# Eight-core attention and ternary feed-forward layer: bias rows on ScalarE's queue, weights in another order on SP's, norm weights spread by a product, another call order

## The chip, the cores and the metric

The kernel runs on the 8 cores of one Trainium2 chip; cores 0 to 3 form one die, 4 to 7 the other. Each core has a TensorE (PE, matmul), a VectorE (DVE), a ScalarE (ACT), a GpSimd (POOL) and a SyncE (SP), which work at once and wait for each other by semaphores. Transfers are issued by SP or ScalarE, each into a queue of its own, and carried by the core's 16 DMA engines. The metric is the time of one execution on the device in microseconds, on the slowest core. Cores work on separate data and do not talk to each other: each has one batch and every second row of it as queries.

## The reference, cut to what matters

```python
q  = (x @ w_q + b_q)                           # 16 heads of 128
kv = (x @ w_down + b_down) @ w_up + b_up       # latent of 64; 4 key heads and 4 value heads
q, k = rmsnorm(q, qn_w), rmsnorm(k, kn_w)      # weight vectors of 128
q, k = rotary(q), rotary(k)
s0  = q[head 0, :64] @ k[head 0, :64].T        # decides which 64 keys each query sees
sel = top_k(causal(s0), 64) | own position
a   = softmax(softcap(q @ k.T) + alibi + mask(sel))
y   = a @ v;  y = y * sigmoid(y @ gate_w + gate_b);  x = layernorm(x + y @ w_o + b_o)
out = layernorm(x + gelu(x @ tern(w1).T + b1) @ tern(w2).T + b2)
```

A core has 512 keys and 256 queries of width 256. `tern` rounds a weight matrix to three values by its mean absolute value.

## The kernel before

Nothing is scheduled by a compiler. Each engine has its program written out as a list of calls (`project(0); project(1); ...`), runs it strictly in that order, and each call waits on semaphores for what it reads and for the buffers it overwrites. So an operation that waits holds back everything behind it on its engine.

The work after the loads goes in *units*: unit 0 is head 0 of the queries, unit 1 the first key head, units 2 and 3 the queries of heads 1 to 3, then for each further key head one key unit and two query units, 13 in all. A unit passes through `project` (PE, into PSUM), `measure` (ACT, sums of squares), `mean_square` and `root` (POOL, the norm's factor), `copy_unit` (ACT), `rotated_sin`, `rotated_cos`, `rotated_sum` (DVE or POOL, the rotation), `unit_scaled`, `turn` (PE, transposed into the layout for scores) and `store_unit` (ACT).

Stages of a core:

- **Front.** Loads; the latent (`latent`, two matmuls, one for each half of `x_down`); the rotation tables on DVE (`table_rows`: cosines and sines from `trig` times the norm weights `nw`); biases. The biases come in as columns (`bias_columns`, 128 partitions), are split on DVE into a high and a low part (`bias_parts`), and are sent by small transfers, 128 pieces of 16 to 64 bytes each, into single rows of on-chip memory: `brow_q` (query biases; in the trace `h_hi_lo<-biases_hi_lo`), two rows of `wB` (key and value biases, `w_up_lo_bias<-biases_hi_lo`) and `brow` (`bias_rows_hi_lo<-biases_hi_lo`). A bias is then added in `project` by one more matmul of a matrix of ones with that row. `project(0)` therefore waits for its weights (`wq_in[0]`) and for both rows of `brow_q` (`brow_in`). `keep_busy(n)` are matmuls of ones whose result nobody reads.
- **Selection.** `selection_scores` and then 16 rounds of `taken` per half on DVE (the 8 largest, then struck out), while PE, ACT and POOL prepare further units. `store_selection` (line 981) is the first operation of it. Then `not_selected`, `own_kept`, `turn_mask` (PE), `distances`, and `biased(s)`, the first head's masked scores.
- **Attention.** Heads 0 to 15: scores, soft cap (ACT), bias (DVE), exponential (ACT), values (PE), gate, output.
- **Feed-forward**, two layer norms, store.

All matmuls are in line 503, a helper; transposes of units in 584, of y in 669. SP's queue before, in this order: two halves of `x_down`; `trig`; `w_up`; then it *waits* until the biases are split, issues two times (`brow_q` row, `wB` row), and goes on with the query weights `x_wq` pieces 1 to 4, constants, the two `brow` rows, `dist`, `gate_w`, `w_o`, `rows`. ScalarE's queue before: `small` (the bias columns and others), the norm weights read once for each of the 128 partitions, and piece 0 of `x_wq` with the transposed queries.

## Time and profile before

| | |
|---|---|
| median of 3 runs | 133.39 us (132.95 to 133.76) |
| profiled execution | 132.6 us |
| its slowest core | core 4, 130.4 us from first to last instruction |
| outside that span | 2.2 us |
| busy shares on core 4 | PE 90%, DVE 70%, ACT 59%, POOL 48% |
| bytes moved on core 4 | 10.81 MB |

The profile is of one execution with a record of each core. A core's span runs from its first to its last instruction. Times inside are microseconds from the start of the span. The granted clock is the share of TensorE's full 2.4 GHz that it was given: 1.00 is 2.4 GHz and 0.50 is 1.2 GHz; those two are the levels. A matmul's end is modelled, so "PE busy" does not prove that PE was at its peak; the time between starts is safer. A group of rows with one line can be many calls, since a helper issues them all.

### The profile page before, as it was taken

Reading aid. Unit: us, or ns where it says so; the run is one execution under the profiler, and the core shown is the slowest. Engines: PE = TensorE matmul, PEld = TensorE weight load, DVE = VectorE, ACT = ScalarE, POOL = GpSimd, SP = SyncE. Lnnn points to the kernel's source line nnn. Section 1 sums busy time; section 2 is a strip of 40 time slices with the busy share of each in tenths; the row PEclk is TensorE's granted clock in tenths of the full one; section 3 lists DMA queues with packets and bytes.
Section 4 is the critical chain, followed back from the end, with each engine's and each line's share of the span. In section 5 each row is a group of like instructions: output and inputs, shape, how many; then the busy total and the mean of one; then the engine's idle time right before and its main releaser. Section 6 shows DMA issues by size and latency. Waiting matters only on the chain.

```text
span 130.4 us, 2295 instructions; the slowest of 8 cores (126.8 to 130.4 us)
## 1 busy us (share of the span) xinstructions
PE 117.8 (90%) x711; PEld 98.8 (76%) x711; DVE 90.8 (70%) x235; ACT 76.3 (59%) x226; POOL 62.3 (48%) x73
## 2 busy tenths in 40 slices
PE   6668599999999888999999999999999999989940
PEld 6236566746759465999988989999999898869930
DVE  5104855099999999999577758692895963469951
ACT  3110633859799649788698758855445642526401
POOL 8300085799999887785399543017114400030020
PEclk9977756999999999999999999999999999999995
DMA  4999999995000000790000000000000000000002
GB/s 90 183 250 291 351 247 324 304 314 204 5 0 3 0 0 0 266 380 3 0 3 3 5 0 0 0 5 0 0 0 0 0 5 0 0 0 0 0 5 80
DMA packets 3899, 10.81 MB, mean 83 GB/s; under 512 B 1328, under 2 KB 1840, under 8 KB 3376
## 3 DMA queue, kind: packets, MB, share of 16 engines
q1 hardware_dynamic: 3456, 9.99, 24.4%
q10 hardware_dynamic: 432, 0.68, 2.6%
q8 instruction: 6, 0.10, 0.3%
q14 instruction: 5, 0.04, 0.1%
HBM read 10.38 MB, written 0.26 MB: 82 GB/s over the span
## 4 chain that ended last, share of the span: by engine, by line
PE 56%; DVE 19%; issue 10%; DMA 9%; SPq 1%; ACT 1%; POOL 1%; POOLq 1%; DVEq 0%
PE psum L503 49%; DVE sel_work L996 7%; DVE top L994 6%; DMA h_hi_lo<-biases_hi_lo 6%; PE psum L584 3%; PE psum L669 3%; DMA bias_columns<-in_small 3%; DVE softcapped L1029 1%; SPq L478 1%; POOL ln_rstd L1219 1%; DVE bn_stats L1101 1%; DVE rotation_terms L436 1%; DVE sel_work L981 1%; POOLq L128 1%; DVE distance L1020 1%
## 5 line engine op out<-in xcount | busy, mean ns | idle before, releaser
L503 PE MATMUL psum<-V_and_twos,probs 128*128 128x129 f32 x192 | 24.2, 276 | 0.0
L503 PEld LDWEIGHTS psum<-V_and_twos,probs 128*128 128x128 f32 x192 | 23.0, 192 | 0.7 <-ACT probs L818 0.4
L448 POOL TENSOR_TENSOR rotated<-rotation_terms 128x512 f32<-128x512 f32 (+2 forms) x12 | 14.6, 1217 | 10.8 <-issue 7.6
L503 PE MATMUL psum<-x_queries_T_and_w_q 128*128 128x512 f32 (+2 forms) x40 | 18.3, 587 | 0.7 <-DMA x_queries_T_and_w_q<-in_x_wq 0.6
L503 PE MATMUL psum<-w_o,y_gated 128*128 128x256 f32 x64 | 16.5, 382 | 0.0
L763 ACT ACTIVATE squares<-psum 128x128 bf16<-128x128 f32 x48 | 12.7, 298 | 6.2 <-PE psum L503 6.2
L1029 DVE SCALAR_TENSOR_TENSOR softcapped<-distance,softcapped 128x640 f32<-128x640 f32 x16 | 13.9, 882 | 1.5 <-ACT softcapped L809 1.5
L1200 POOL TENSOR_TENSOR rstd<-mean_squares,minus_half 128x4 f32<-128x4 f32 (+2 forms) x13 | 14.5, 1114 | 0.7
L1214 POOL TENSOR_SCALAR rope_tables<-x_queries_T_and_w_q,w_half_scale 128x512 f32<-128x512 f32 x4 | 7.0, 1740 | 16.1 <-DVE w_half_scale L1048 11.8
L503 PEld LDWEIGHTS psum<-x_queries_T_and_w_q 128*128 128x128 f32 x40 | 8.0, 224 | 7.0 <-issue 4.6
L503 PE MATMUL psum<-qT_hi_lo,kT_hi_lo 128*128 128x512 f32 (+3 forms) x72 | 12.9, 328 | 0.0
L818 ACT ACTIVATE probs<-softcapped 128x640 f32<-128x640 f32 x16 | 11.6, 736 | 2.0 <-DVE softcapped L1029 1.7
L503 PEld LDWEIGHTS psum<-w_o,y_gated 128*128 128x128 f32 x64 | 11.3, 190 | 1.4 <-DVE y_gated L1092 0.3
L503 PEld LDWEIGHTS psum<-qT_hi_lo,kT_hi_lo 128*128 128x128 f32 x72 | 11.3, 188 | 1.2 <-issue 0.2
L1219 POOL TENSOR_TENSOR ln_rstd<-ln_var,minus_half 128x2 f32<-128x2 f32 x2 | 1.9, 925 | 20.9 <-DVE ln_var L1109 20.9
L503 PEld LDWEIGHTS psum<-ones_square 128*128 128x128 f32 x56 | 9.2, 248 | 2.2 <-DVE ones_square L917 1.0
L763 ACT ACTIVATION_READ_ACCUMULATOR squares<-psum 128x1 f32 x48 | 10.8, 230 | 0.0
L1194 POOL TENSOR_SCALAR mean_squares<-sum_squares 128x4 f32<-128x4 f32 (+2 forms) x13 | 3.1, 239 | 15.1 <-ACT squares L763 14.3
L503 PE MATMUL psum<-ones_square 128*128 128x128 f32 x56 | 9.3, 334 | 1.0 <-DVE ones_square L917 1.0
L503 PE MATMUL psum<-y_T,gate_w 128*128 128x256 f32 x32 | 9.8, 387 | 0.0
L996 DVE MATCH_REPLACE8 sel_work<-top,sel_work 128x256 f32<-128x256 f32 (+1 forms) x16 | 8.6, 542 | 0.0
L994 DVE MAX8 top<-sel_work 128x8 f32<-128x256 f32 (+1 forms) x16 | 8.4, 552 | 0.2
(114 smaller groups left out, 248.6 us busy)
## 6 DMA issues: line engine op xcount, KB each, us to landing
w_o<-in_w_o SPq DMA_DIRECT2D x1, 2048.0 KB, 18.3
x_queries_T_and_w_q<-in_w SPq DMA_DIRECT2D x2, 1024.0 KB, 7.7
x_queries_T_and_w_q<-in_x_wq SPq DMA_DIRECT2D x3, 512.0 KB, 8.6
gate_w<-in_gate_w SPq DMA_DIRECT2D x1, 1024.0 KB, 11.9
x_keys_T_and_w_down<-in_x_down SPq DMA_DIRECT2D x2, 320.0 KB, 4.8
w_up_twice<-in_w_up SPq DMA_DIRECT2D x1, 512.0 KB, 11.5
softcapped<-in_trig SPq DMA_DIRECT2D x1, 384.0 KB, 9.7
x_queries_T_and_w_q<-in_x_wq ACTq DMA_DIRECT2D x1, 384.0 KB, 10.5
```

The costliest lines, as they stand in the source:

```text
L448: ops.tensor_tensor(s, rot[:, i % 2, 0, 0:HD * n], rot[:, i % 2, 1, 0:HD * n], ALU.add).then_inc(added[i], 1)
L503: return pe.matmul(o, lhsT, rhs, start=start, stop=stop, skip_group_check=True)
L584: m = pe.transpose(o, qn[:, i % 2, HD * n:HD * (n + 1)], ident)
L669: m = pe.transpose(yT_ps[:, P * j:P * (j + 1)], yq[:, s % 2, j, :], ident)
L763: m = nc.scalar.activation(sq[:, i % 2, HD * n:HD * (n + 1)], unit_psum(i)[:, HD * n:HD * (n + 1)], ACT.Square, accum_out=ssq[:, i, n:n + 1])
L818: nc.scalar.activation(live(pr[:, s % 2, :]), halves(capped_head(s)), ACT.Exp, scale=SOFTCAP).then_inc(probs_done, 1)
L994: nc.vector.max(top8[:, j, :], v).then_inc(topk_link[j], 1)
L996: nc.vector.match_replace(v, top8[:, j, :], v, TAKEN).then_inc(topk_link[j], 1)
L1029: nc.vector.scalar_tensor_tensor(v, D[:].rearrange("p (k c) -> p k c", c=STEP), -slope(s) / SOFTCAP, v, ALU.mult, ALU.add).then_inc(biased ...
L1200: nc.gpsimd.tensor_tensor(rstd[:, i, 0:n], msq[:, i, 0:n], mhalf[:, 0:n], ALU.pow).then_inc(rstd_done, 1)
L1214: nc.gpsimd.tensor_scalar(below[:, 0, :], wraw[:, i, o], wscale[:, 2 + i:3 + i], None, ALU.is_lt).then_inc(compared, 1)
L1219: nc.gpsimd.tensor_tensor(lnr[:, n, :], lnv[:, n, :], mhalf[:, 0:NQT], ALU.pow).then_inc(lnr_done, 1)
```

## The change

Bias rows go out from ScalarE's queue instead of SP's; ScalarE issues all six before it computes anything but one value (a copy that brings in its function table). The six are ordered `wB`, `wB`, `brow_q`, `brow_q`, `brow`, `brow`. SP no longer waits for the split, and takes piece 0 of `x_wq` as well, ahead of `trig`. `w_up` is loaded in two parts, its first 128 columns early and the rest later. The norm weights are loaded as one row into a corner of the `w_o` buffer, two of the four vectors get their signs there, and `spread_norms` multiplies that row by ones into PSUM bank 6, from where `table_rows` reads it; SP's load of `w_o` waits for that product. Separate semaphores for the cosine and sine terms become one. `turn(1)` waits for the tables, because it writes bank 6. `keep_busy(6)` behind the latent becomes `keep_busy(2)`. The lists of calls of all four computing engines are reordered.

```diff
@@ sync
-            sp.dma_start(trig_in.rearrange("p c n h -> p (c n h)"), trig).then_inc(trig_loaded, 16)
-            sp.dma_start(wup[:], w_up).then_inc(wup_in, 16)
-            sp.wait_ge(bias_split, 1)
-            sp.wait_ge(setup_pool, 3)
-            sp.wait_ge(setup_dve, 2)
-            for part in range(2):
-                sp.dma_start(brow_q[part:part + 1, :].bitcast(F32), bhl[:, part, 0:NQ // P].bitcast(F32)).then_inc(brow_in, 16)
-                sp.dma_start(wB[LATENT + part:LATENT + part + 1, :].bitcast(F32), bhl[:, part, BC:].bitcast(F32)).then_inc(bup_in, 16)
-            for i in range(1, 5):
-                at = slice(KD * TQ + WQ_AT[i], KD * TQ + WQ_AT[i + 1])
+            sp.dma_start(wup[:, 0:HD], w_up[:, 0:HD]).then_inc(wup_in[0], 16)
+            for i in range(5):
+                at = slice(KD * TQ + WQ_AT[i] if i else 0, KD * TQ + WQ_AT[i + 1])
                 sp.dma_start(xwq[:, at], x_wq[:, at]).then_inc(wq_in[i], 16)
+                if i == 0:
+                    sp.dma_start(trig_in.rearrange("p c n h -> p (c n h)"), trig).then_inc(trig_loaded, 16)
                 if i == 1:
                     sp.dma_start(con[:, 0:C_OFFDIAG], table[:, 0:C_OFFDIAG]).then_inc(con_in, 16)
+                    sp.dma_start(wup[:, HD:], w_up[:, HD:]).then_inc(wup_in[1], 16)
...
+            sp.wait_ge(nw_spread, 1)
             sp.dma_start(wo[:], w_o).then_inc(wo_in, 16)
@@ tensor
+            def spread_norms():
+
+                pe.wait_ge(nw_signed, 2)
+                mm(nw, ones[0:1, :], nrow, True, True).then_inc(nw_spread, 1)
...
+                if i == 1:
+                    pe.wait_ge(key_tables, 4)
+                    pe.wait_ge(row_tables, 4)
...
-            keep_busy(6); latent(); keep_busy(6); project(0); project(1); project(2); project(3); keep_busy(4); turn(0)
+            keep_busy(6); latent(0); latent(1); spread_norms(); keep_busy(2); project(0); project(1); project(2); project(3)
@@ scalar
-            act.dma_start(nw, norm_w.partition_broadcast(P)).then_inc(nw_loaded, 16)
-            act.dma_start(xwq[:, 0:KD * TQ + WQ_AT[1]], x_wq[:, 0:KD * TQ + WQ_AT[1]]).then_inc(wq_in[0], 16)
+            act.dma_start(nrow, norm_w.unsqueeze(0)).then_inc(norm_row_in, 16)
+            act.wait_ge(setup_dve, 1)
+            nc.scalar.activation(warm[:], ones[:, 0:1], ACT.Copy)
+            act.wait_ge(bias_split, 1)
+            act.wait_ge(setup_pool, 3)
+            act.wait_ge(setup_dve, 2)
+            for part in range(2):
+                act.dma_start(wB[LATENT + part:LATENT + part + 1, :].bitcast(F32), bhl[:, part, BC:].bitcast(F32)).then_inc(bup_in, 16)
+            for part in range(2):
+                act.dma_start(brow_q[part:part + 1, :].bitcast(F32), bhl[:, part, 0:NQ // P].bitcast(F32)).then_inc(brow_in, 16)
+            for part in range(2):
+                act.dma_start(brow[part:part + 1, :].bitcast(F32), bhl[:, part, NQ // P:BC].bitcast(F32)).then_inc(layer_bias_in, 16)
@@ vector
-            bias_parts(0); bias_parts(1); signs(1); signs(3); table_rows(KEY_COS, 0); table_rows(ROW_COS, 0)
+            signs(1); bias_parts(0); bias_parts(1); signs(3); latent_low(); table_rows(ROW_COS, 0); up_high(); up_low()
...
```

ScalarE's queue and program, the start of its list before (the first three rows are the transfers it issued):

```order
L847 DMA bias_columns<-in_small 128x53
L848 DMA sel_work<-in_norm_w 128x512
L849 DMA x_queries_T_and_w_q<-in_x_wq 128x768
L852 ACT_TABLE_LOAD
L852 ACTIVATE bias_columns<-bias_columns 128x16
L857 ACTIVATE latent_T_hi_lo<-psum,bias_columns 128x512
L865 ACTIVATE w_up_hi_hi<-w_up_twice 128x896
L860 ACTIVATE latent_T_hi_ones<-latent_T_hi_lo 64x512
L763 ACTIVATE squares,sum_squares<-psum 128x128 x12
```

And now:

```order
L847 DMA bias_columns<-in_small 128x53
L848 DMA w_o<-in_norm_w 1x512
L850 ACT_TABLE_LOAD
L850 ACTIVATE gelu_warm<-ones_square 128x1
L855 DMA w_up_lo_bias<-biases_hi_lo 1x128x8 x2
L857 DMA h_hi_lo<-biases_hi_lo 1x128x16 x2
L859 DMA bias_rows_hi_lo<-biases_hi_lo 1x128x4 x2
L867 ACTIVATE latent_T_hi_lo<-psum,bias_columns 128x512
L870 ACTIVATE latent_T_hi_ones<-latent_T_hi_lo 64x512
L764 ACTIVATE squares,sum_squares<-psum 128x128 x6
L875 ACTIVATE w_up_hi_hi<-w_up_twice 128x896
L764 ACTIVATE squares,sum_squares<-psum 128x128 x6
```

The six bias transfers stand ahead of the latent's copy, and the copy of the rest of `w_up` stands behind the first six squares.

SP's queue, the same stretch before and now in one piece of the difference:

```order
 L469 DMA x_keys_T_and_w_down<-in_x_down 128x640 x2
-L470 DMA softcapped<-in_trig 128x768
-L471 DMA w_up_twice<-in_w_up 128x1024
-L477 DMA h_hi_lo<-biases_hi_lo 1x128x16
-L478 DMA w_up_lo_bias<-biases_hi_lo 1x128x8
-L477 DMA h_hi_lo<-biases_hi_lo 1x128x16
-L478 DMA w_up_lo_bias<-biases_hi_lo 1x128x8
-L481 DMA x_queries_T_and_w_q<-in_x_wq 128x768
-L483 DMA constants<-in_table 128x384
-L481 DMA x_queries_T_and_w_q<-in_x_wq 128x1024 x3
```

```order
+L470 DMA w_up_twice<-in_w_up 128x128
+L473 DMA x_queries_T_and_w_q<-in_x_wq 128x768
+L475 DMA softcapped<-in_trig 128x768
+L473 DMA x_queries_T_and_w_q<-in_x_wq 128x768
+L477 DMA constants<-in_table 128x384
+L478 DMA w_up_twice<-in_w_up 128x896
+L473 DMA x_queries_T_and_w_q<-in_x_wq 128x1024 x3
```

The small transfers are gone from SP's queue, and the weights stand in the order in which units need them.

POOL's list around the sum of unit 5, before (the first row of line 448 here is unit 5's sum, the second unit 6's):

```order
L423 TENSOR_TENSOR rotation_terms<-unrotated,rope_tables 128x512
L436 TENSOR_TENSOR rotation_terms<-unrotated,rope_tables 128x8x32
L448 TENSOR_TENSOR rotated<-rotation_terms 128x512
L1194 TENSOR_SCALAR mean_squares<-sum_squares 128x4 x2
L1200 TENSOR_TENSOR rstd<-mean_squares,minus_half 128x4
L1194 TENSOR_SCALAR mean_squares<-sum_squares 128x4
L448 TENSOR_TENSOR rotated<-rotation_terms 128x512
```

And now (the first is unit 6's sum, the second unit 5's):

```order
L437 TENSOR_TENSOR rotation_terms<-unrotated,rope_tables 128x8x32
L448 TENSOR_TENSOR rotated<-rotation_terms 128x512
L1201 TENSOR_SCALAR mean_squares<-sum_squares 128x4 x2
L1207 TENSOR_TENSOR rstd<-mean_squares,minus_half 128x4
L448 TENSOR_TENSOR rotated<-rotation_terms 128x512
```

Unit 5's sum, for which DVE's `rotated_sin(7, 0)` waits, has moved behind unit 6's sum, two mean squares and one root. On DVE that waiting call has moved from between the two `not_selected` to behind `distances(1)`, right ahead of `biased(0)`.

## Rows read from the trace of the kernel before

**Rows 1.** Cores: span and mean granted clock of the fastest and the slowest.

```profile
core 0: 126.8 us, clock 0.995
...
core 4: 130.4 us, clock 0.949
```

**Rows 2.** Line 981, the selection's first operation: core 0's row, then core 4's.

```profile
L981 DVE TENSOR_TENSOR sel_work<-psum,constants x2: 407/416/425, 22.5 to 24.5; 128x256 f32<-128x256 f32 x2
...
L981 DVE TENSOR_TENSOR sel_work<-psum,constants x2: 402/412/423, 26.3 to 28.3; 128x256 f32<-128x256 f32 x2
```

**Rows 3.** Chain that ended last, core 4's front: start, length, what.

```profile
0.73 3.42 DMA bias_columns<-in_small
...
4.63 0.51 SPq L477
...
6.44 7.88 DMA h_hi_lo<-biases_hi_lo
...
14.36 8.97 PE psum L503 x32
...
26.27 0.43 DVE sel_work L981
```

**Rows 4.** ScalarE's queue on core 4: packets, MB; norm weights: KB, us to landing.

```profile
q10 hardware_dynamic: 432, 0.68, 2.6%
...
sel_work<-in_norm_w ACTq DMA_DIRECT2D x1, 256.0 KB, 7.0
```

**Rows 5.** Core 4, lines 469 and 481: first and last issue; us to landing.

```profile
L469 SPq DMA_DIRECT2D x_keys_T_and_w_down<-in_x_down x2: 380/402/425, 0.7 to 1.2; - x2
...
DMA to landing us min/median/max: 3.2/4.8/6.4
...
L481 SPq DMA_DIRECT2D x_queries_T_and_w_q<-in_x_wq x4: 510/634/667, 7.9 to 10.3; - x4
...
DMA to landing us min/median/max: 6.8/8.2/10.4
```

**Rows 6.** Stretches of core 4: PE, PEld, DVE, ACT, POOL busy, granted clock, DMA share, GB/s.

```profile
6.00:8.00 2.00, 0.43 (x1) 0.30 (x2) 0.00 (x0) 0.00 (x0) 0.00 (x0) 0.97 0.82 159
...
12.00:14.00 2.00, 0.71 (x4) 0.52 (x4) 1.75 (x7) 0.33 (x1) 0.00 (x0) 1.00 1.04 315
...
16.00:18.00 2.00, 2.00 (x9) 1.70 (x9) 0.92 (x4) 0.92 (x7) 1.49 (x3) 0.50 1.03 286
```

**Rows 7.** The same view of core 0.

```profile
12.00:14.00 2.00, 1.50 (x10) 1.19 (x9) 1.32 (x5) 1.33 (x2) 0.00 (x0) 1.00 1.01 339
...
16.00:18.00 2.00, 2.00 (x9) 1.21 (x8) 1.48 (x4) 1.37 (x10) 1.72 (x4) 1.00 0.99 307
```

**Rows 8.** Instructions in order of time, core 0: PE on `project(0)`'s bias and `project(2)`.

```profile
13.25 0.33 PE L503 MATMUL psum<-h_hi_lo,ones_r 128*128 128x128 f32 x1 [0.50 <-DMA h_hi_lo<-biases_hi_lo]
...
15.14 1.51 PE L503 MATMUL psum<-x_queries_T_and_w_q 128*128 128x384 f32 x4
```

**Rows 9.** Instructions in order of time, core 4: `project(2)` and DVE's rest of `w_up`.

```profile
14.68 1.08 DVE L967 TENSOR_TENSOR w_up_lo_bias<-w_up_twice,w_up_hi_hi 64x896 fp32r<-64x896 f32 x1
...
17.10 2.87 PE L503 MATMUL psum<-x_queries_T_and_w_q 128*128 128x384 f32 x4
```

**Rows 10.** Core 4, selection and part of attention, columns as in rows 6.

```profile
27.00:45.00 18.00, 17.89 (x81) 12.04 (x81) 17.62 (x52) 14.96 (x74) 17.15 (x22) 1.00 0.24 81
...
60.00:80.00 20.00, 20.00 (x146) 18.66 (x146) 14.41 (x34) 15.65 (x31) 11.41 (x13) 1.00 0.01 2
```

**Rows 11.** Instructions in order of time, core 4: POOL at unit 5's sum; DVE at `rotated_sin(7, 0)` and `distances`.

```profile
43.13 1.27 POOL L448 TENSOR_TENSOR rotated<-rotation_terms 128x512 f32<-128x512 f32 x1
...
45.20 1.08 POOL L1200 TENSOR_TENSOR rstd<-mean_squares,minus_half 128x4 f32<-128x4 f32 x1
...
44.99 0.42 DVE L436 TENSOR_TENSOR rotation_terms<-unrotated,rope_tables 128x256 f32<-128x256 f32 x1
...
46.45 1.26 DVE L1020 SCALAR_TENSOR_TENSOR distance<-psum,distance 128x128 f32<-128x128 bf16 x6
```

More of the change, by code:

```diff
@@ L261, in layer_program @@
         xk_in = [sem(f"xk_in{k}") for k in range(KD)]
-        wup_in = sem("wup_in")
+        wup_in = [sem(f"wup_in{i}") for i in range(2)]
         cols_in = sem("cols_in")
@@ L290, in layer_program @@
         rstd_done = sem("rstd_done")
-        cos_done = [sem(f"cos_done{i}") for i in range(NU)]
-        sin_done = [sem(f"sin_done{i}") for i in range(NU)]
+        terms_done = [sem(f"terms_done{i}") for i in range(NU)]
         added = [sem(f"added{i}") for i in range(NU)]
@@ L751, in _ @@
-            second(0); first(5, 1); first(6, 0); first(7, 0); second(1); first(6, 1); first(7, 1); second(2); second(3)
-            second(4); second(5); second(6); second(7)
+            keep_busy(6); latent(0); latent(1); spread_norms(); keep_busy(2); project(0); project(1); project(2); project(3)
+            keep_busy(4); turn(0); project(4); turn(1); values_of(0); selection_scores(0); selection_scores(1); project(5)
+            project(6); scores(0); values_of(1); turn(2); project(7); turn(3); project(8); values_of(2); scores(1)
@@ new lines, in _ @@
+            project(9); turn(4); values_of(3); project(10); project(11); scores(2); turn_mask(0); turn_mask(1); project(12)
+            turn(5); values(0); scores(3); turn(6); turn_y(0); values(1); pair_scores(4); gate(0); turn(7); values(2)
+            turn_y(1); values(3); gate(1); pair_scores(6); turn(8); turn_y(2); output(0); gate(2); turn(9); values(4)
+            turn_y(3); output(1); gate(3); values(5); turn_y(4); pair_scores(8); gate(4); turn(10); output(2); turn_y(5)
+            output(3); gate(5); values(6); values(7); turn_y(6); pair_scores(10); output(4); turn(11); gate(6); values(8)
@@ new lines, in _ @@
+            output(5); turn(12); turn_y(7); values(9); pair_scores(12); gate(7); values(10); turn_y(8); pair_scores(14)
+            gate(8); values(11); output(6); turn_y(9); output(7); output(8); gate(9); turn_y(10); values(12); gate(10)
+            turn_y(11); output(9); values(13); gate(11); output(10); turn_y(12); values(14); gate(12); turn_y(13)
+            values(15); gate(13); turn_y(14); output(11); output(12); gate(14); turn_y(15); output(13); gate(15); output(14)
+            output(15); keep_busy(12, 6); turn_x1(0); turn_x1(1); second_bias(0); second_bias(1); first(0, 0); first(1, 0)
@@ L754, in _ @@
+            first(2, 0); first(0, 1); first(3, 0); first(1, 1); first(2, 1); first(3, 1); first(4, 0); first(4, 1)
+            first(5, 0); second(0); first(7, 0); first(6, 0); first(5, 1); second(1); first(6, 1); first(7, 1); second(2)
+            second(3); second(4); second(5); second(6); second(7)
         @block.scalar
@@ new lines, in _ @@
+            table_rows(KEY_COS, 0); table_rows(ROW_COS, 1); table_rows(ROW_SIN, 0); table_rows(KEY_COS, 1)
+            table_rows(KEY_SIN, 0); table_rows(KEY_SIN, 1); table_rows(ROW_SIN, 1); rotated_sin(dve, nc.vector, 0, 0)
+            rotated_sin(dve, nc.vector, 0, 1); rotated_cos(dve, nc.vector, 0); rotated_sin(dve, nc.vector, 1, 0)
+            rotated_sin(dve, nc.vector, 1, 1); rotated_cos(dve, nc.vector, 1); up_low_rest(); rotated_sum(dve, nc.vector, 1)
+            bf16_identity(); unit_scaled(dve, nc.vector, 1); store_selection(0, True); taken(0, 0)
@@ new lines, in _ @@
+            rotated_cos(pool, nc.gpsimd, 3); mean_square(5); rotated_sin(pool, nc.gpsimd, 4, 0); root(5)
+            rotated_sum(pool, nc.gpsimd, 3); rotated_cos(pool, nc.gpsimd, 4); rotated_sin(pool, nc.gpsimd, 4, 1)
+            rotated_sum(pool, nc.gpsimd, 4); rotated_sin(pool, nc.gpsimd, 5, 0); rotated_sin(pool, nc.gpsimd, 6, 0)
+            rotated_sin(pool, nc.gpsimd, 6, 1); rotated_cos(pool, nc.gpsimd, 5); rotated_cos(pool, nc.gpsimd, 6)
+            rotated_sin(pool, nc.gpsimd, 5, 1); rotated_sum(pool, nc.gpsimd, 6); mean_square(6); mean_square(7); root(6)
```

178 lines of the change are left out of this document (74 added, 104 removed).

## Prediction, made before the changed kernel had run

> **What bounds the kernel now.** I read the cores' spans first, then the first operation of the selection on each core, the chain that ended last on the slowest core, the transfers, and the stretches with their clock.
>
> The reader should see first that the spans follow the front. Core 0 starts its selection at 22.5 us and has a span of 126.8; core 4 starts at 26.3 and has 130.4 [rows 1, 2]. The rest takes 104.3 and 104.1 us, so it is the same on both: a microsecond won or lost ahead of the selection is one of the kernel's time, and the slowest core counts. In the selection DVE is busy 17.62 of 18.00 us and POOL 17.15; from 60 to 80 us PE is busy all 20.00 [rows 10]. There is little air behind the front for an order of calls to win.
>
> The chain shows what the front waits for on core 4: SP issues the last needed bias row at 6.44, it lands 7.88 us later, at 14.36 the bias matmul of `project(0)` starts, and 11.9 us of mainly PE work later the selection starts, at 26.27 [rows 3]. On core 0 the bias matmul starts at 13.25 [rows 8] and the selection 9.25 us later [rows 2]. The 2.7 us between 11.9 and 9.25 are TensorE's clock. On core 4 PE was busy for 0.71 us of the stretch from 12 to 14 us and had 0.50 (1.2 GHz) from 16 to 18 [rows 6]; core 0 was busy 1.50 us of the same stretch and kept 1.00 (2.4 GHz) [rows 7]. The four 384-column matmuls of `project(2)` took 2.87 us on core 4 and 1.51 on core 0 [rows 8, 9].
>
> So there are two terms: when the last `brow_q` row lands, and whether PE is slow when it lands.
>
> **The change part by part.**
>
> *Landing of the bias rows.* On SP they stand behind `trig` and `w_up`, and the last needed one takes 7.88 us [rows 3]. On ScalarE's queue only the bias columns and one short norm row stand ahead. But the rows take turns with SP's loads. How that works shows at the start: the bias columns (128 x 53 values, 26.5 KB, ScalarE's queue) took from 0.73 to 4.15 us, and the first half of the keys (128 x 640, 320 KB, SP's queue) was issued at 0.7 and landed 3.2 later [rows 3, 5]. Both have 128 pieces, one per partition. They land together although one has twelve times the bytes, so the queues alternate piece by piece. A bias row has 128 pieces too. The page's packet count agrees: 432 packets for ScalarE's three transfers are three times 128 pieces and 48 more [rows 4], so a piece is a packet even at 212 bytes.
>
> Split and first issue come at about 4.8 (4.63 now, and one small `signs` stands ahead of the split) [rows 3]. The first row lands 3.4 later like the columns, 8.2. `brow_q`'s second row is the fourth, so three more follow, each in the time of about one load on SP. That pace I read from the weights: line 481's first lands at 7.9 + 6.8 = 14.7, its last at 10.3 + 10.4 = 20.7 [rows 5]; in those 6.0 us three loads of 512 KB landed, or six transfers if constants and the two small `brow` ones count. That is 1.0 to 2.0 us each. The loads beside which the rows will go are of 384 KB and less, so I take 1.4: 8.2 + 3 × 1.4 = 12.4. Bounds: three times the issue of 0.51 [rows 3] gives 9.8, three times 2.0 gives 14.2. Against 14.36 the gain is 2.0 us, between 4.6 and 0.2.
>
> Two rules of the Trainium skill pull apart here, both in "DMA: Bandwidth & Descriptors". Its section on queues, rings and completion order says that an engine drains a whole packet, some 9 to 17 descriptors, before it turns to the next queue; by that a row would go out in one turn and the sum would be the bound of 9.8. The trace speaks against it, by the packet count above. Its section "Issuing engines are not separate DMA queues" says that issuing from another engine saves only the issue time; by that the rows would still land near 14.3 and the change would be worth nothing. The trace speaks against that too, by the columns that landed beside the keys and not behind them.
>
> *ScalarE's issues.* Six at 0.51 us [rows 3] or somewhat more end at 8 to 9, and the latent's copy starts then. That is covered by the wait of `project(0)` until 12.4; with rows at 9.8 the cover is gone and it could cost up to 1 us.
>
> *Norm weights as a row.* Now 256 KB in 7.0 us [rows 4], while only 159 GB/s moved between 6 and 8 us [rows 6]. Without it keys, `trig` and weights come 1 to 2 us sooner. None of them lands last, so I count nothing. The product of 512 columns is one matmul on an idle PE, and the tables are done before the squares of unit 0: nothing. `w_o` waiting for the product: nothing, it is issued long after.
>
> *Order on PE.* The queries' weights come earlier and `keep_busy(6)` is now 2. The second half of the keys lands at 1.2 + 6.4 = 7.6 now [rows 5] and sooner without the norm weights' traffic; a latent matmul, the product and two fillers follow. By that estimate PE has its last work at about 9 us, and waits until 12.4: over 3 us idle, more than on core 4 now. So I expect the 1.2 GHz level when `project(0)` goes on, on most cores, also on those that keep 2.4 GHz now. I take core 4's 11.9 for the way to the selection: 12.4 + 11.9 = 24.3, which is 2.0 before 26.3.
>
> *Order on DVE.* The rest of `w_up`, 1.08 us [rows 9], now stands ahead of `rotated_sum(1)`. At the slow clock PE hides it, being later; at 2.4 GHz it costs up to 1.1.
>
> *Order around the mask.* `rotated_sin(7, 0)`, 0.42 us [rows 11], leaves the path to `turn_mask`: −0.3. It needs unit 5's sum, which now comes later by a sum (1.27), a root (1.08) and two small squares, near 2.7 us: 44.4 becomes 47.1 on core 4's clock of now. DVE gets there after `distances`, which end at 47.7, less 0.4 [rows 11]. It fits by 0.2; so 0 to +0.5. The rest of the order I count at 0 ± 0.8, PE being full.
>
> *Sum*, against the profiled execution (130.4 of span and 2.2 around it): 132.6 − 2.0 − 0.3 = 130.3. The median of the runs stands 0.8 above the profiled execution, so I expect 131.1 as the median.
>
> **The rivals.**
>
> *Early rows, chance 0.22.* The rows go out at the pace of their issue, 9.8, PE idles under 1 us and keeps 2.4 GHz. Then 9.8 + 9.25 + 1.1 = 20.2, gain 6.1, median near 127; with the slow clock 9.8 + 11.9 = 21.7, gain 4.6, median 128.5. For it: the rows are tiny. Against: the columns were as well, and waited for their turns.
>
> *No change, 0.14.* The rows land near 14.2, or what is won there is lost to longer slow clocks: 133.
>
> *Slower, 0.10.* Turn-taking costs more than 2.0 us a row. The norm weights, next on this queue behind the columns, took 7.0 us to the columns' 3.4 [rows 3, 4], nearly 4 us for their own turns. At 2.5 a row the fourth lands at 15.7, the selection starts at 27.6, median 134.7. It decides from 2.05 us a row. Against it: those were pieces of 2 KB themselves.
>
> **How the numbers follow.** Forecast 0.54, and the three rivals. This kernel's runs lie within 0.8 us, so 0.5%, 0.67 us, is about what can be told from no change. The forecast's own range, with rows from 11.6 to 13.4, is 129.6 to 132.4. Outer: early rows at the slow clock reach 128.5, some of the warm case is left out below; above, the case of no change is taken in, with the stall of up to 0.5. I give 127.8 to 133.4. Faster 0.76, same 0.14, slower 0.10.
>
> **What would show it.** The fourth row's matmul at 12.4 on the slowest core; a clock of 0.50 for some of the next 5 us on most cores; the selection's first operation at 24.3; 104 us behind it; DVE's `rotated_sin(7, 0)` with a wait under 0.5. I am wrong if the rows land near 10 or beyond 14, if PE stays at 2.4 GHz, or if the part behind the selection's start is not within 1 us of 104.

## The result, and the profile after

The changed kernel takes 138.40 us, median of 6 runs (138.16 to 139.3), against 133.39 (132.9 to 134.12) for the kernel before on the same chip: a ratio of 1.044 with a 95% interval of 1.039 to 1.048. It is slower by some 5 us where 131.1 was forecast. Times here and below are medians of all runs, while a ratio leaves out the runs in a second, slower state of the chip, so the two need not divide exactly.

The cores of the changed kernel (fastest and slowest; answers to [rows 1]):

```profile
core 2: 134.3 us, clock 0.948
...
core 5: 137.1 us, clock 0.927
```

The selection's first operation, core 2 and then core 5 (answers to [rows 2]):

```profile
L990 DVE TENSOR_TENSOR sel_work<-psum,constants x2: 414/420/425, 29.7 to 30.9; 128x256 f32<-128x256 f32 x2
...
L990 DVE TENSOR_TENSOR sel_work<-psum,constants x2: 413/418/424, 32.6 to 33.8; 128x256 f32<-128x256 f32 x2
```

The selection starts at 32.6 on the slowest core, where it was 26.3. Behind it come 137.1 − 32.6 = 104.5 us on core 5 and 104.6 on core 2, against 104.1 and 104.3 before. So nearly all of the loss is in the front: 6.3 us of the 6.7 by which the slowest core is longer in the profiled executions (139.3 us, the longest of the six, and 132.6). The chain of core 5 names it (start, length, what; answers to [rows 3]):

```profile
0.72 4.48 DMA bias_columns<-in_small
...
7.29 0.83 ACTq L857
...
8.15 11.82 DMA h_hi_lo<-biases_hi_lo
...
20.01 8.79 PE psum L497 x24
```

The last `brow_q` row is issued 1.7 us later than before and takes 11.82 us instead of 7.88. The transfers of `wB`, of `brow_q` and of the query weights on core 5 (first and last issue; us from issue to landing; answers to [rows 5]):

```profile
L855 ACTq DMA_DIRECT2D w_up_lo_bias<-biases_hi_lo x2: 536/784/1033, 5.7 to 6.2; - x2
DMA to landing us min/median/max: 8.1/9.4/10.6
...
L857 ACTq DMA_DIRECT2D h_hi_lo<-biases_hi_lo x2: 832/847/862, 7.3 to 8.1; - x2
DMA to landing us min/median/max: 9.6/10.7/11.8
...
L473 SPq DMA_DIRECT2D x_queries_T_and_w_q<-in_x_wq x5: 429/730/823, 2.1 to 7.1; - x5
DMA to landing us min/median/max: 6.6/10.8/12.7
```

The four rows land near 13.8, 16.8, 16.9 and 20.0: the first 8.1 us after its issue, the others on average 2.1 us apart (1.6 to 2.0 on the other cores). All five weight loads are issued by 7.1, where SP used to begin with piece 1 at 7.9 [rows 5].

PE stands idle meanwhile, at the lower clock (core 5: PE, PEld, DVE, ACT, POOL busy, granted clock, DMA share, GB/s; answers to [rows 6]), and then works slowly (in order of time; answers to [rows 8, 9]):

```profile
16.00:18.00 2.00, 0.00 (x0) 0.00 (x0) 0.00 (x0) 0.00 (x0) 0.00 (x0) 0.50 1.04 297
```

```profile
20.01 0.48 PE L497 MATMUL psum<-h_hi_lo,ones_r 128*128 128x128 f32 x1 [10.55 <-DMA h_hi_lo<-biases_hi_lo]
...
23.05 2.87 PE L497 MATMUL psum<-x_queries_T_and_w_q 128*128 128x384 f32 x4
```

PE waits 10.55 us, `project(2)` takes the 2.87 us of the slow level, and the selection starts 12.6 us after the row. The DMA share is 0.93 to 1.11 in every stretch of 2 us from 8 to 20: the engines do not idle, they carry other things.

Around the mask the new order works the way that was forecast (core 5, POOL's sum of unit 5 and DVE in order of time; answers to [rows 11]):

```profile
52.19 1.28 POOL L448 TENSOR_TENSOR rotated<-rotation_terms 128x512 f32<-128x512 f32 x1
...
52.11 1.26 DVE L1029 SCALAR_TENSOR_TENSOR distance<-psum,distance 128x128 f32<-128x128 bf16 x6
53.55 0.43 DVE L437 TENSOR_TENSOR rotation_terms<-unrotated,rope_tables 128x256 f32<-128x256 f32 x1 [0.18 <-issue]
53.90 0.82 DVE L1038 SCALAR_TENSOR_TENSOR softcapped<-distance,softcapped 128x640 f32<-128x640 f32 x1
```

The last row is `biased(0)`, 21.3 us behind the selection's start. That is 0.8 sooner than before, 48.4 − 26.3 = 22.1 on core 4:

```profile
48.38 1.55 DVE L1029 SCALAR_TENSOR_TENSOR softcapped<-distance,softcapped 128x640 f32<-128x640 f32 x2
```

The end is still 0.4 later (104.5 us behind the start against 104.1), so more is lost after it than won there.

### The profile page after: what moved, and what is told of

Same layout as the page of the kernel before. It is cut to its first block, busy times and chain, and to the rows that moved or that the text cites. A ratio compares the mean times of both kernels' runs of the same rounds, so it can differ in the third digit from the quotient of the medians.

```text
span 137.1 us, 2282 instructions; the slowest of 8 cores (134.3 to 137.1 us)
## 1 busy us (share of the span) xinstructions
PE 117.3 (86%) x705; PEld 97.6 (71%) x705; DVE 91.8 (67%) x235; ACT 76.1 (55%) x227; POOL 63.0 (46%) x73
## 2 busy tenths in 40 slices
DMA packets 3901, 10.55 MB, mean 77 GB/s; under 512 B 1329, under 2 KB 1969, under 8 KB 3378
## 4 chain that ended last, share of the span: by engine, by line
PE 52%; POOL 13%; issue 13%; DMA 12%; DVE 2%; ACT 2%; ACTq 2%; POOLq 1%; DVEq 0%
PE psum L497 47%; DMA h_hi_lo<-biases_hi_lo 9%; POOL rotated L448 4%; DMA bias_columns<-in_small 3%; POOL rotation_terms L437 3%; POOL rotation_terms L424 3%; PE psum L670 3%; PE psum L585 2%; POOL rstd L1207 2%; ACTq L855 1%; POOL mean_squares L1201 1%; ACT squares L764 1%; ACTq L857 1%; DVE softcapped L1038 1%; DVE bn_stats L1109 1%
## 5 line engine op out<-in xcount | busy, mean ns | idle before, releaser
L497 PE MATMUL psum<-x_queries_T_and_w_q 128*128 128x512 f32 (+2 forms) x40 | 18.9, 604 | 0.0
L1220 POOL TENSOR_SCALAR rope_tables<-x_queries_T_and_w_q,w_half_scale 128x512 f32<-128x512 f32 x4 | 7.6, 1910 | 22.1 <-DVE w_half_scale L1057 18.7
L497 PE MATMUL psum<-h_hi_lo,ones_r 128*128 128x512 f32 (+2 forms) x10 | 7.6, 757 | 10.5 <-DMA h_hi_lo<-biases_hi_lo 10.5
L1038 DVE SCALAR_TENSOR_TENSOR softcapped<-distance,softcapped 128x640 f32<-128x640 f32 x16 | 14.7, 922 | 0.0
L1207 POOL TENSOR_TENSOR rstd<-mean_squares,minus_half 128x4 f32<-128x4 f32 (+2 forms) x13 | 13.8, 1064 | 0.5
L497 PE MATMUL psum<-qT_hi_lo,kT_hi_lo 128*128 128x512 f32 (+3 forms) x72 | 12.6, 324 | 0.5 <-issue 0.5
L1201 POOL TENSOR_SCALAR mean_squares<-sum_squares 128x4 f32<-128x4 f32 (+2 forms) x13 | 3.2, 245 | 20.6 <-ACT squares L764 19.7
L497 PEld LDWEIGHTS psum<-qT_hi_lo,kT_hi_lo 128*128 128x128 f32 x72 | 11.1, 188 | 1.6 <-issue 0.7
L497 PEld LDWEIGHTS psum<-h_hi_lo,ones_r 128*128 128x128 f32 x10 | 2.4, 244 | 12.8 <-DMA h_hi_lo<-biases_hi_lo 10.7
L1225 POOL TENSOR_TENSOR ln_rstd<-ln_var,minus_half 128x2 f32<-128x2 f32 x2 | 1.4, 710 | 16.9 <-DVE ln_var L1117 16.9
L826 ACT ACTIVATE y_T<-psum 128x256 f32<-128x256 f32 x16 | 6.1, 384 | 4.4 <-PE psum L670 3.3
## 6 DMA issues: line engine op xcount, KB each, us to landing
w_o<-in_w_o SPq DMA_DIRECT2D x1, 2048.0 KB, 20.6
```

What stands on the lines that cost most here:

```text
L497: return pe.matmul(o, lhsT, rhs, start=start, stop=stop, skip_group_check=True)
L826: nc.scalar.activation(yn[:, s % 2, :], yT_ps, ACT.Copy).then_inc(yn_done, 1)
L1038: nc.vector.scalar_tensor_tensor(v, D[:].rearrange("p (k c) -> p k c", c=STEP), -slope(s) / SOFTCAP, v, ALU.mult, ALU.add).then_inc(biased ...
L1201: nc.gpsimd.tensor_scalar(msq[:, i, 0:n], ssq[:, i, 0:n], 1.0 / HD, RMS_EPS, ALU.mult, ALU.add).then_inc(msq_done, 1)
L1207: nc.gpsimd.tensor_tensor(rstd[:, i, 0:n], msq[:, i, 0:n], mhalf[:, 0:n], ALU.pow).then_inc(rstd_done, 1)
L1220: nc.gpsimd.tensor_scalar(below[:, 0, :], wraw[:, i, o], wscale[:, 2 + i:3 + i], None, ALU.is_lt).then_inc(compared, 1)
```

## Experiments

Four theories of the cause are set against each other. **A**: a row lands behind all bytes that either queue issued before it. **B**: the rows' queue gets turns from the start, one row for one load of SP. **C**: the call order or the norm row costs. **D**, formed after the first four runs: a row waits first for what the engines had already taken up at its issue, and from there on each row costs about one load's turn. Ratios are to the kernel before on the same chip.

**Rows on ScalarE's queue, alone.** The kernel before, with

```diff
@@ sync
-            sp.wait_ge(bias_split, 1)
...
-                sp.dma_start(brow_q[part:part + 1, :]...).then_inc(brow_in, 16)
-                sp.dma_start(wB[LATENT + part:LATENT + part + 1, :]...).then_inc(bup_in, 16)
...
-                sp.dma_start(brow[part:part + 1, :]...).then_inc(layer_bias_in, 16)
@@ scalar
             act.dma_start(xwq[:, 0:KD * TQ + WQ_AT[1]], ...).then_inc(wq_in[0], 16)
+            act.wait_ge(bias_split, 1)
...
+                act.dma_start(wB[LATENT + part:LATENT + part + 1, :]...).then_inc(bup_in, 16)
...
+                act.dma_start(brow_q[part:part + 1, :]...).then_inc(brow_in, 16)
...
+                act.dma_start(brow[part:part + 1, :]...).then_inc(layer_bias_in, 16)
```

> The kernel before with one part of the change alone: all six rows on ScalarE's queue, behind the columns, the norm weights and the first piece of the query weights; SP does not wait. Theory A: some 3.3 MB are ahead, the fourth row lands at 20 or later, time 138.5 to 140, so this part alone explains the whole loss. Theory B: the first row at 12.5 to 14, three more at 1.6 each, fourth at 17.3 to 19, time 136 to 137.5. Theory C: 133, as before.

136.58 us, ratio 1.026 (1.020 to 1.032). Core 7, the slowest (chain, then the selection):

```profile
7.47 10.61 DMA h_hi_lo<-biases_hi_lo
```

```profile
L982 DVE TENSOR_TENSOR sel_work<-psum,constants x2: 404/414/425, 30.7 to 32.7; 128x256 f32<-128x256 f32 x2
```

The fourth row lands at 18.1 and the selection starts at 30.7 instead of 26.3. This one part loses some 3 us without the new order, the norm row or the new order of loads, so C can't be the main cause. The row and the time are where B had them, and not where A had them.

**SP waits for the split only.** The changed kernel, with

```diff
                 if i == 0:
                     sp.dma_start(trig_in..., trig).then_inc(trig_loaded, 16)
+                    sp.wait_ge(bias_split, 1)
```

> The changed kernel, but SP waits for the bias split right behind the transfer of trig, before it issues the second piece of the query weights; the rows stay on ScalarE's queue. Theory A (a row lands behind the bytes that either queue had issued before it; the change lost because SP no longer holds back, and some 3.0 MB instead of 1.5 MB are ahead of the rows): the fourth row lands at 11 to 12 us instead of 19 to 20, the selection starts near 24 on the slowest core instead of 32.6, time 130 us. Theory B (rows on a queue of their own advance one for each load of SP, about 1.6 us a row, whatever was issued before): the fourth row lands at 15 to 16, selection near 28, time 134. Theory C (the order of calls or the norm row is what costs): no change, 138.

136.87 us, ratio 1.023 (1.014 to 1.033). Core 5, the slowest:

```profile
L856 ACTq DMA_DIRECT2D w_up_lo_bias<-biases_hi_lo x2: 531/566/601, 4.7 to 5.2; - x2
DMA to landing us min/median/max: 6.2/7.3/8.4
...
L858 ACTq DMA_DIRECT2D h_hi_lo<-biases_hi_lo x2: 762/797/832, 5.9 to 6.7; - x2
DMA to landing us min/median/max: 8.1/9.3/10.5
```

The first row lands at 10.9 instead of 13.8, since less is ahead of it; but the fourth comes only at 17.2, 2.1 us a row, as SP issues loads beside the rows. Neither A nor B gives both. The wait alone wins back about half of the loss (1.044 to 1.023).

**SP waits until four rows are issued.** As above, but SP waits for a small ScalarE operation placed behind the two issues of `brow_q`:

```diff
+                    sp.wait_ge(rows_out, 2)
@@ scalar
-            nc.scalar.activation(warm[:], ones[:, 0:1], ACT.Copy)
+            nc.scalar.activation(warm[:], ones[:, 0:1], ACT.Copy).then_inc(rows_out, 1)
...
                 act.dma_start(brow_q[part:part + 1, :]...).then_inc(brow_in, 16)
+            act.wait_ge(rows_out, 1)
+            nc.scalar.activation(warm[:], ones[:, 0:1], ACT.Copy).then_inc(rows_out, 1)
```

> The changed kernel, but SP waits behind trig until ScalarE has issued the four rows that project(0) and project(1) need (two of wB, two of brow_q). Theory A: some 1.5 MB ahead and nothing more, fourth row at 10.5 to 11.5, time 129.5 to 130. Theory B: while SP is held there is little to take turns with, so the rows land at 10.5 to 11.5 as well, 129.5 to 130, clearly (4 us) ahead of the kernel that only waits for the split. Theory C: 138.

131.54 us, ratio 0.988 (0.981 to 0.996). Core 2:

```profile
L859 ACTq DMA_DIRECT2D h_hi_lo<-biases_hi_lo x2: 622/622/622, 6.3 to 7.0; - x2
DMA to landing us min/median/max: 3.1/3.9/4.6
```

The fourth row lands at 11.6, and on the eight cores the selection starts at 21.7 to 23.4. Nothing but SP's wait and that small operation was changed, and 7 us came back: what SP issued before the rows were out is the cause of the loss.

How the engines share their turns is less clear. Until the split is done, this kernel and the one that waits for the split only have issued the same loads, yet the first row takes 3.0 to 4.8 us on the eight cores here and 5.1 to 6.6 there. So loads that SP issues at the same moment as the row or after it count for the first row too, and not only what the engines had already taken up: D does not give this pair.

**Rows back on SP.** The changed kernel, with the four rows issued by SP behind `trig` after the wait for the split, the two `brow` rows behind the weights, and none by ScalarE.

```diff
@@ sync
                     sp.dma_start(trig_in..., trig).then_inc(trig_loaded, 16)
+                    sp.wait_ge(bias_split, 1)
...
+                    for part in range(2):
+                        sp.dma_start(brow_q[part:part + 1, :]...).then_inc(brow_in, 16)
+                        sp.dma_start(wB[LATENT + part:LATENT + part + 1, :]...).then_inc(bup_in, 16)
```

> The changed kernel with the rows back on SP: behind trig SP waits for the split, issues the four rows in the order of the kernel before and goes on with the weights; the two layer-bias rows go out behind the weights. Norm row, order of loads and order of calls stay changed. Theory A: like the kernel in which SP waits until the rows are issued, within 0.5 us, 129.5 to 130.5, since the queue does not matter. Theory B: 130 too, but 4 us ahead of the kernel that waits for the split only. Theory C: 138.

132.07 us, ratio 0.981 (0.970 to 0.993). Core 4:

```profile
L480 SPq DMA_DIRECT2D h_hi_lo<-biases_hi_lo x2: 515/558/601, 5.1 to 6.3; - x2
DMA to landing us min/median/max: 4.1/4.2/4.2
...
L990 DVE TENSOR_TENSOR sel_work<-psum,constants x2: 415/420/425, 23.0 to 24.2; 128x256 f32<-128x256 f32 x2
```

Issue to landing is some 3 to 5 us on either queue. Between these two kernels the queue makes no difference that can be told; what SP issues among the rows does.

**Rows issued late.** The changed kernel, in which ScalarE waits for piece 1 of the query weights before it issues the rows.

```diff
             act.wait_ge(bias_split, 1)
+            act.wait_ge(wq_in[1], 16)
```

> The changed kernel, but ScalarE issues the six rows only after the second piece of the query weights has landed (near 11.3 us), when SP has issued everything up to w_o and rows, so the order of issue is wholly against them. It tells apart how the rows share the engines. Theory A as a single line (a row lands behind all that either queue had issued before it): the fourth row lands behind gate_w, at 24 us or later, perhaps behind w_o at 30. Theory D (ScalarE's queue does get its turn, one row for one load of SP, but only behind what the engines had already taken up when the row was issued): first row 6 to 8 us after its issue, near 18 to 19, three more at 1.6, fourth near 23. Theory B (turns from the start, one row for one load of SP): first row at 14, fourth at 19, as early as in the changed kernel although issued 5 us later.

148.61 us in the one run. Core 4, where the rows came soonest, with `dist` and `gate_w` on SP below them:

```profile
L856 ACTq DMA_DIRECT2D w_up_lo_bias<-biases_hi_lo x2: 532/616/699, 10.8 to 11.3; - x2
DMA to landing us min/median/max: 6.7/7.1/7.6
L858 ACTq DMA_DIRECT2D h_hi_lo<-biases_hi_lo x2: 622/692/763, 12.1 to 12.7; - x2
DMA to landing us min/median/max: 8.2/10.1/11.9
L480 SPq DMA_DIRECT2D distance<-in_dist x1: 554/554/554, 7.5 to 7.5; - x1
DMA to landing us min/median/max: 13.9/13.9/13.9
L481 SPq DMA_DIRECT2D gate_w<-in_gate_w x1: 654/654/654, 8.1 to 8.1; - x1
DMA to landing us min/median/max: 15.7/15.7/15.7
```

The first row lands at 17.5, ahead of `dist` (21.4) and `gate_w` (23.8), which were issued 3 us before it: A falls by this row, though the fourth comes where A had it, at 24.6 here and at 30.2 on core 1. The first row takes 6.7 us though nothing is left ahead of it on its own queue: B falls. D has the first row about right (17.5 to 19.1 on the eight cores) and is 1.6 to 7 us short for the fourth; the last turns are beside `gate_w` and `w_o`, whose pieces are of 8 and 16 KB instead of 4.

**Smaller pieces.** The changed kernel, with each 512 KB load of query weights issued as two.

```diff
-                sp.dma_start(xwq[:, at], x_wq[:, at]).then_inc(wq_in[i], 16)
...
+                    mid = (at.start + at.stop) // 2
+                    sp.dma_start(xwq[:, at.start:mid], x_wq[:, at.start:mid]).then_inc(wq_in[i], 16)
+                    sp.dma_start(xwq[:, mid:at.stop], x_wq[:, mid:at.stop]).then_inc(wq_in[i], 16)
```

> The changed kernel with the three 512 KB loads of query weights each issued as two loads of half the columns, so that a piece is 2 KB instead of 4 KB. Theory D (a row waits first for what the engines have already taken up, then takes turns with SP's loads piece by piece, so that each further row costs about one load of 128 pieces): first row near 14 as in the changed kernel, further rows at about half the pace there (0.8 to 1.0 instead of 1.5 to 2.1 us), fourth row at 16.5 to 17.5, selection 2 to 3 us sooner, 135.5 to 136.5. Rival (turns go by bytes, or the rows wait for all the bytes issued before them): fourth row at 19 to 20 as now, 138.

137.61 us in the one run. Core 5:

```profile
L860 ACTq DMA_DIRECT2D w_up_lo_bias<-biases_hi_lo x2: 532/736/941, 4.9 to 5.5; - x2
DMA to landing us min/median/max: 8.2/8.7/9.1
L862 ACTq DMA_DIRECT2D h_hi_lo<-biases_hi_lo x2: 751/870/988, 6.4 to 7.5; - x2
DMA to landing us min/median/max: 8.7/9.1/9.5
```

Fourth row at 17.0 on this core (20.0 uncut), first at 13.1, so 1.3 us a row against 2.1. Over the eight cores the difference is smaller: 1.3 to 1.7 us a row against 1.6 to 2.1. Beside the larger pieces of the run before it was 2.4 to 3.7. So the pace goes with the size of the pieces, as D has it, but far from in proportion. The selection's start on the slowest core gained 1.7 us (30.9), less than the 2 to 3 expected, and one run's time stands between the two sides. D is not shown by it.

**The bytes of the norm weights.** The kernel with the rows on SP, with the old load added into memory unused until the selection.

```diff
+            act.dma_start(work[:, 0:4 * HD], norm_w.partition_broadcast(P)).then_inc(extra_in, 16)
```

> The kernel with the rows back on SP, and one thing more: the 256 KB of norm weights for 128 partitions, as in the kernel before, are loaded on ScalarE's queue into memory that nothing reads before the selection. The row and its product stay. It prices the bytes that the norm row saved, which the prediction counted at nothing. If bytes ahead of the rows cost what the whole front shows (about 0.2 MB a us), the fourth row lands 1.2 us later, at 11.5 to 12.4, and the time is 133. Rival (nothing, as predicted): 132.1.

132.67 us, ratio 0.994 (0.990 to 0.997). Core 4, the slowest:

```profile
L481 SPq DMA_DIRECT2D h_hi_lo<-biases_hi_lo x2: 520/560/601, 4.7 to 5.9; - x2
DMA to landing us min/median/max: 7.9/8.0/8.2
...
L992 DVE TENSOR_TENSOR sel_work<-psum,constants x2: 414/418/423, 26.6 to 27.7; 128x256 f32<-128x256 f32 x2
```

The row lands at 14.1 and the selection starts at 26.6 here; in the kernel without the load the latest core starts at 23.0. On the eight cores the last `brow_q` row lands at 11.9 to 14.7, and without the load at 10.2 to 11.1: that the norm row brings the bias rows forward is shown. The ratios are 0.994 and 0.981 with overlapping intervals, so the price in time is open between nothing and some 2 us.

**The order of calls, alone.** The kernel before with the changed lists from the selection on (`project(5)`, `store_unit(0)`, `store_selection(0)`, POOL from unit 2's sum).

```diff
@@ vector
-            not_selected(1); rotated_sin(dve, nc.vector, 7, 0); not_selected(0); own_kept(0); own_kept(1); distances(0)
-            distances(1); rotated_cos(dve, nc.vector, 7); biased(0); biased(1); unit_scaled(dve, nc.vector, 6)
+            taken(1, 14); taken(0, 15); taken(1, 15); not_selected(1); not_selected(0); own_kept(0); own_kept(1)
+            distances(0); distances(1); rotated_sin(dve, nc.vector, 7, 0); biased(0); rotated_cos(dve, nc.vector, 7)
...
```

> The kernel before with one part of the change alone: the lists of calls from the selection on (PE from project(5), ScalarE from store_unit(0), DVE from store_selection(0), POOL from the sum of unit 2) as in the changed kernel; all transfers, the norm weights and the order ahead of the selection stay. If the order costs what the changed kernel shows behind the start of its selection (104.4 to 104.9 against 104.0 to 104.4), the selection starts as before, biased(0) comes 0.8 us sooner behind it, the end 0.4 later, and the time is 133.8, 0.4 above before. Rival: the order is worth 0.3 less, as predicted, since the mask path is 0.8 shorter: 133.1.

134.10 us, ratio 1.014 (0.996 to 1.031), which cannot tell the two sides apart. The trace can: core 4's selection starts at 24.3 and its span is 128.7, 104.4 behind it, and seven cores have 104.4 to 104.5 (one 104.7), against 104.0 to 104.4 before. So the order costs some 0.3 us there.

**What early rows uncover.** In the kernel in which SP waits for four issues, core 4 shows (DVE's wait, then PE's):

```profile
DVE w_up_lo_bias L980 <- ACT w_up_hi_hi L879: 2.0, 1, 2.0
```

```profile
PE psum L499 <- DVE w_up_lo_bias L980: 1.5, 1, 1.5
```

The rest of `w_up` is now late, on four of the eight cores by 0.6 to 2.0 us. Two ways to mend it were tried on that kernel. First its load goes ahead of piece 1 of the query weights:

```diff
                     sp.wait_ge(rows_out, 2)
+                    sp.dma_start(wup[:, HD:], w_up[:, HD:]).then_inc(wup_in[1], 16)
...
-                    sp.dma_start(wup[:, HD:], w_up[:, HD:]).then_inc(wup_in[1], 16)
```

> The kernel in which SP waits until the four rows are issued, with one load moved: the rest of w_up goes out first behind that wait, ahead of the second piece of the query weights. Rows at 10 to 11.5 us uncovered DVE's wait for the rest of w_up (it came 16.7 on core 4, and the key's rotation sum stood behind it). If that is the bound of the front now, the selection starts 1 to 2 us sooner, at 20.5 to 21.5, and the time is 130.0 to 130.5. Rival: the second piece of the query weights, now 1.4 us later, holds project(2), and nothing is won: 131.5.

132.04 us, ratio 0.995 (0.989 to 1.000): nothing is won, as the rival has it, and PE waits for a piece of the query weights, up to 2.0 us on core 7. Then its split and unit 4 are moved off the way to the selection:

```diff
@@ tensor
-            keep_busy(4); turn(0); project(4); turn(1); values_of(0); selection_scores(0); selection_scores(1); project(5)
+            keep_busy(4); turn(0); turn(1); selection_scores(0); selection_scores(1); project(4); values_of(0); project(5)
@@ scalar
-            store_latent(0); store_latent(1); measure(0); measure(1); up_high(); measure(2); measure(3); store_unit(0)
-            copy_unit(2); store_unit(1); measure(4); ...
+            store_latent(0); store_latent(1); measure(0); measure(1); measure(2); measure(3); up_high(); store_unit(0)
+            store_unit(1); copy_unit(2); measure(4); ...
@@ vector
-            ...; rotated_cos(dve, nc.vector, 1); up_low_rest(); rotated_sum(dve, nc.vector, 1)
-            bf16_identity(); unit_scaled(dve, nc.vector, 1); store_selection(0, True); taken(0, 0)
+            ...; rotated_cos(dve, nc.vector, 1); rotated_sum(dve, nc.vector, 1)
+            bf16_identity(); unit_scaled(dve, nc.vector, 1); up_low_rest(); store_selection(0, True); taken(0, 0)
```

> The kernel in which SP waits until the four rows are issued, with the work that only later units need taken off the way to the selection: the rest of w_up is split on DVE behind the scaling of unit 1, ScalarE copies it behind the fourth measure, and PE makes unit 4 and the first values behind the selection's scores. If early rows uncovered that way as the front's next bound, the selection starts at 18.5 to 20 instead of 21.7 to 23.4, and the time falls by 1 to 3 us to 128.5 to 130.5 (POOL's sums of units 5 and 6 may hold biased(0) and give back a part). Rival: the selection starts sooner but the units behind it are late by as much: 131.5.

132.94 us, ratio 0.997 (0.993 to 1.001): nothing is won here either. Core 2 starts its selection at 20.6, yet has a span of 127.7, 107.1 behind the start; all eight cores have 107.0 to 107.4, whether they start at 20.6 or at 23.9. So it is not the early start that costs. The edit put unit 4 and the values behind the selection's scores, and they and the units behind them are late now; that is argued from the edit, and no run puts them back one by one.

**Old order with early rows.** Four kernels took the lists of before from the selection on, each on one of the kernels above. With the first mend:

> The same, with the lists of calls from the selection on as in the kernel before. If the new order costs 0.4 to 0.5 us behind the selection whatever the front is, 0.5 less than the kernel with the new order: 129.5 to 130. Rival: the old order was made for a selection that starts at 26 and runs into late loads with one that starts at 21: as long or longer.

131.62 us, ratio 0.994 (0.989 to 1.000), the parts behind the start 104.0 to 104.3; 0.4 below the new order, as expected, but the intervals of the ratios overlap. With the second mend:

> The same with the lists of calls from the selection on as in the kernel before. If that order is 0.4 better behind the selection whatever the front does: 0.4 below the kernel with the new order. Rival: with a selection that starts 2 us sooner its later units are late, and it is the slower one.

132.62 us, ratio 0.995 (0.991 to 0.999): no difference to tell, and 106.0 to 107.2 behind the start. With the rows on SP:

> The kernel with the rows back on SP (loads in the order of need, norm weights as a row), and the lists of calls from the selection on as in the kernel before. If the new order costs a fixed 0.4 behind the selection, also where the selection starts at 22 to 23, the part behind its start is 104.0 to 104.4 on every core and the time 0.4 to 0.8 below that of the new order, 131.3 to 131.7; of all kernels here it should then stand lowest against the kernel before, at a ratio of 0.98 to 0.985. Rival: with early rows POOL's units are what the part behind the start waits for, as in the kernels with the late rest of w_up; then that part grows to 105 or 106 and the time is 132 or more.

131.98 us, ratio 0.985 (0.976 to 0.994). Six cores have 104.1 to 104.3 behind the start; two have 105.7 and 106.7, for a reason that comes next. With SP waiting for four issues:

> The same with the rows on ScalarE's queue and SP held until the four are issued. If the queue does not matter once nothing is issued between the rows, within 0.5 us of the kernel with the rows on SP, 131 to 131.7. Rival: ScalarE's six issues ahead of the latent's copy cost up to 1 us now that the rows are early: 132 to 132.7.

131.74 us, ratio 0.984 (0.975 to 0.992), 0.2 us from the kernel with the rows on SP: the queue makes no difference that can be told. These two, the kernel with the rows on SP and the one that waits for four issues are 1 to 2% faster than the kernel before, with intervals that end below 1; which is best cannot be told.

**What takes a part of the early start back.** In the kernel that waits for four issues, core 7 is the slowest. It has 107.1 us behind the start of its selection (22.2), the other seven cores 104.4 to 105.0. Two stretches of core 7, then the later one on core 5:

```profile
20.00:22.00 2.00, 1.01 (x5) 0.52 (x5) 0.00 (x0) 1.98 (x10) 1.85 (x4) 1.00 1.04 338
...
24.00:26.00 2.00, 2.00 (x3) 0.91 (x4) 1.97 (x7) 1.14 (x4) 2.00 (x3) 0.50 1.10 340
```

```profile
24.00:26.00 2.00, 2.00 (x7) 0.98 (x6) 2.00 (x7) 1.83 (x11) 2.00 (x4) 1.00 0.92 328
```

PE on core 7 was busy for 1.01 of the 2.00 us ahead of the start, and then had 1.2 GHz from 22 to 28; the other cores kept 2.4 GHz, core 5 with 1.04 us in the same stretch. It is the same with the 105.7 and 106.7 above, and with 106.9 on core 7 of the last kernel: these cores alone had 0.50 behind the start. So TensorE's clock accounts for them, and not the units on POOL that the rival names. Only in the two kernels with the late rest of `w_up` do cores without such a fall have 106 to 107 as well.

## Why the prediction was wrong

*Landing of the rows: wrong, and nearly the whole loss.* The step that failed is "the first row lands 3.4 later like the columns, 8.2". It landed at 13.8 on core 5: 5.6 of the 7.6 us by which the fourth row missed 12.4. Of the 5.6, 0.9 is a later issue (5.7 and not 4.8, as the columns landed later), and 4.7 is the way from issue to landing, 8.1 us instead of 3.4. The columns were issued when nothing was ahead of them; the row was issued beside loads that SP had been issuing since 0.7. A transfer on a queue of its own does not start fresh. With SP held until the rows are out the first row took 3.0 to 4.8 us, so the 3.4 would have been about right there. In the kernel before, SP's wait for the split and the place of the rows in SP's own list had kept the loads back; the change took both away, and the wait alone wins back only about half.

The second part, the pace of later rows, was too small: 1.6 to 2.1 us a row against 1.4. It was priced beside loads "of 384 KB and less"; SP was issuing 512 KB loads by then, in pieces of 4 KB, and the pace goes with the size of the pieces.

*The rivals.* "Slower" had the sign, but not the mechanism: only core 5 reached its 2.05 us a row, and it took over the same first row. "No change" went with the Trainium skill's "DMA: Bandwidth & Descriptors", section "Issuing engines are not separate DMA queues", by which another engine's queue saves issue time only. I set it aside by the columns that landed beside the keys. That was a wrong reading: the same section has the transfers of all engines interleave, so the columns agree with it. The pair of kernels with four rows on either queue agrees with it too: 131.54 and 132.07. The Trainium skill's other rule, of a whole packet drained in one turn, gave 9.8 because I counted only the rows' own turns. By it SP's loads take whole turns as well, so the runs with loads between the rows do not decide between turns by piece and turns by packet.

*Clock: right.* 0.50 while PE waits, and a way of 12.6 us to the selection on core 5, 0.7 more than core 4's 11.9 before.

*ScalarE's issues: right only because of the cover.* They end near 10.5 and not at 8 to 9, still long before the fourth row.

*Norm row: wrong.* "I count nothing" looked at what lands last among the big loads. Its bytes were ahead of the bias rows, for which `project(0)` waits: with them the latest selection starts at 26.6 instead of 23.0.

*Rest of `w_up`: right as far as it went.* At the slow clock it costs nothing. With early rows the price on core 4 is a wait of 2.0 us for its load, and not 1.1 of work.

*Order: half right.* DVE stood idle for 0.18 us ahead of the operation that needs unit 5's sum (forecast 0 to 0.5), and `biased(0)` came 0.8 sooner; the end is 0.4 later and not 0.3 sooner, within the ±0.8 of the rest. Where the attention loses it again is not settled, since PE is shown busy in both kernels.

## What to carry to other kernels

A wait in an issuing engine's list can be what keeps a small urgent transfer early: before taking it out, count what will then be issued ahead of that transfer and between its parts, on every queue. Price a small transfer by the landing of one that was issued into the same load, not by one issued into empty engines. And when an early start is won, look for the next late thing at once: here a selection 3 us sooner became some 1.6 to 2.5 us of time (ratios 0.988 and 0.981). The rest of `w_up` was then late on some cores, and on others TensorE's clock fell behind the start.

## What the runs showed that I had not expected

A small transfer can overtake loads issued 3 us earlier on another queue, and still take 6.7 us with nothing ahead of it on its own (the late rows, core 4).

The granted clock of a row can be wrong. Core 4 of the changed kernel reads 1.00 here, yet its `project(2)` takes the 2.87 us of the slow level:

```profile
22.00:24.00 2.00, 2.00 (x6) 1.34 (x6) 0.60 (x3) 1.53 (x9) 1.59 (x3) 1.00 1.00 291
```

```profile
22.23 2.87 PE L497 MATMUL psum<-x_queries_T_and_w_q 128*128 128x384 f32 x4
```

The starts say the same, and no modelled end is in them: the next matmul starts 2.09 us later here, 2.10 on core 5 and 1.05 on core 0 of the kernel before, at 2.4 GHz. And the way from the fourth row to the selection is 12.6 us on both cores.

One of DVE's mask operations lasted longer beside a long POOL operation. In the kernel with the late rest of `w_up`, core 2:

```profile
39.78 1.31 POOL L449 TENSOR_TENSOR rotated<-rotation_terms 128x512 f32<-128x512 f32 x1
...
L1023 DVE TENSOR_TENSOR not_selected<-not_selected,constants x2: 414/894/1373, 40.0 to 41.3; 128x256 bf16<-128x256 bf16 x2
```

On core 2 of the changed kernel both of these took 0.42 beside an operation of 128x4 on POOL. The 0.95 us is a part of what the kernel with the late rest gives back; that POOL is the cause is argued from the overlap and was not tried alone.
